# Two turned blocks of a scan moved from VectorE to ScalarE and GpSimd, and a routing stage laid out anew

## What was changed

In the scan, the fourth of the four turned steps of a unit (blocks 6 and 7) is no longer multiplied and added by VectorE. ScalarE scales both blocks by C out of PSUM into a new buffer, and GpSimd adds that buffer to `y_acc`, three units later in its order. In the routing stage the ranks move to bank 3 and the late logits to bank 4, the waits between ranks and placing that the shared bank needed go, the shared expert's second half runs three slots behind the choices (21 slots instead of 19), ScalarE scales w2 by one expert at a time in place of four large GpSimd products, and the tile table is begun in slot 18 and its products are issued in slot 19. Waits and names that only follow from this are left out below.

```diff
@@ -531,6 +532,7 @@
             STEPS = ((0, 1), (2, 3), (4, 5), (6, 7))
+            ON_DVE, ON_ACT = 3, 3
             BY_PE = len(STEPS)
@@ -595,6 +598,16 @@
                         act.activation(decay(k), tanh_z[:, k, :], ACT.Exp, scale=DA_HALF / SHARP).then_inc(decay_made, 1)
+
+                    def scale_y(j):
+                        b, n = j // N, j % N
+                        act.wait_ge(turned, BY_PE * j + ON_ACT + 1)
+                        wait(act, y_pooled, j - 1)
+                        for i, t in enumerate(STEPS[ON_ACT]):
+                            last = act.activation(scaled[j % 2][:, i * D:(i + 1) * D],
+                                                  bank[:, TURN + (BY_PE * j + ON_ACT) % 2, i * D:(i + 1) * D], ACT.Copy,
+                                                  scale=c_tok[:, b * TB + t, n:n + 1])
+                        last.then_inc(y_scaled, 1)
@@ -642,6 +655,8 @@
                             keep_gate(q)
+                        if j > 0:
+                            scale_y(j - 1)
                         if j + 1 < UNITS:
@@ -694,6 +711,16 @@
                         last.then_inc(xn2_made, 1)
+
+                    def add_scaled(j):
+                        b, n = j // N, j % N
+                        if n == 0:
+                            pool.wait_ge(acc_loaded[b % ACCS], 16 * (b // ACCS + 1))
+                        pool.wait_ge(y_scaled, j + 1)
+                        wait(pool, y_pooled, j)
+                        onto = y_acc[b % ACCS][:, 6:8, :]
+                        pool.tensor_tensor(onto, onto, scaled[j % 2][:].rearrange("p (t d) -> p t d", t=2), ALU.add)\
+                            .then_inc(y_pooled, 1)
@@ -712,17 +739,25 @@
                             times_dt(b + 1, n - 6)
+                        if j > 2:
+                            add_scaled(j - 3)
                         for g in group_at(j, ROOTED):
...
                             normalise(g)
+                    add_scaled(UNITS - 3)
                     add_square(UNITS - 2)
+                    add_scaled(UNITS - 2)
                     add_square(UNITS - 1)
+                    add_scaled(UNITS - 1)
...
                         pe.wait_ge(scanned, 2 * (j + 1))
-                        wait(pe, y_added, BY_PE * j + q - 1)
+                        if q == 1:
+                            wait(pe, y_scaled, j)
+                        else:
+                            wait(pe, y_added, ON_DVE * j + q - (1 if q > 1 else 0))
                         for i, t in enumerate(STEPS[q]):
@@ -847,14 +883,13 @@
                             add_y(j - 1, 2)
-                            add_y(j - 1, 3)
                         if n == 1 and b > 0:
...
                             keep_logits(g)
-                    for q in range(BY_PE):
+                    for q in range(ON_DVE):
                         add_y(UNITS - 1, q)
@@ -1412,6 +1448,7 @@
             tile_hot = [b2[0:COLS, (g % HOTS) * XT:(g % HOTS + 1) * XT] for g in range(GROUPS)]
+            tile_hot[HOTS:] = [xnT[0:COLS, k, 0:XT] for k in range(GROUPS - HOTS)]
             empty, ids_f = b2[:, 0:XT], b2[:, XT:2 * XT]
@@ -1464,7 +1501,8 @@
-            SLOTS_ALL = GROUPS + 3
+            BEHIND = 3
+            SLOTS_ALL = GROUPS + BEHIND + 2
             LATE_SLOTS = LATE * KS
@@ -1537,12 +1575,13 @@
                             store_late(e)
-                        if 0 <= s - 2 < GROUPS:
-                            store_xm(s - 2)
-                        if 2 <= s < GROUPS:
-                            load_xm(s)
-                        for q in range(KS * (s + 1), KS * (s + 2)):
-                            if q < GROUPS * KS:
+                        j = s - BEHIND
+                        if 0 <= j - 2 < GROUPS:
+                            store_xm(j - 2)
+                        if 2 <= j < GROUPS:
+                            load_xm(j)
+                        for q in range(KS * (j + 1), KS * (j + 2)):
+                            if HIDS <= q < GROUPS * KS:
                                 load_hid(q)
@@ -1561,12 +1600,6 @@
                         pool.tensor_tensor(off[:], minus_mean[:], rstd[:], ALU.mult).then_inc(off_made, 1)
-
-                    def scale_w2(m):
-                        k, e0, e1 = m // 2, (0, EH)[m % 2], (EH, E)[m % 2]
-                        rows_k = w2[:, k, :].rearrange("p (e d) -> p e d", e=E)[:, e0:e1, :]
-                        pool.tensor_tensor(rows_k, rows_k, wmul[:, k, e0:e1].unsqueeze(2).to_broadcast([P, e1 - e0, D]),
-                                           ALU.mult).then_inc(w_scaled, 1)
@@ -1601,15 +1634,13 @@
                                 rstds(n)
-                        if 0 <= s - 9 < 4:
-                            pool.wait_ge(w2_loaded, 16 * (1 + W2N))
-                            scale_w2(s - 9)
...
                         wait(pe, xnT_made, n)
+                        wait(pe, logits_kept, n)
                         for k in range(KD):
@@ -1620,25 +1651,23 @@
                             for k in range(KD):
-                                last = pe.matmul(bank[:, 3, i * (E + 1):i * (E + 1) + E], xnT[:, k, i * P:(i + 1) * P],
+                                last = pe.matmul(bank[:, 4, i * (E + 1):i * (E + 1) + E], xnT[:, k, i * P:(i + 1) * P],
                                                  gate[:, k, :], start=(k == 0), stop=(k == KD - 1))
...
                         wait(pe, rank_read, g)
-                        wait(pe, out_kept, g - 3)
-                        pe.matmul(bank[0:E, 7, 64 + g:65 + g], seen[g % 2][:, 0, :], ones[:, 0:1], start=True, stop=True)
+                        pe.matmul(bank[0:E, 3, 64 + g:65 + g], seen[g % 2][:, 0, :], ones[:, 0:1], start=True, stop=True)
                         if g == GROUPS - 1:
-                            pe.matmul(bank[0:E, 7, 65 + g:66 + g], seen[0][:, 0, :], ones[:, 0:1], start=True, stop=True)
-                        pe.matmul(bank[:, 7, 0:GT * E], earlier, taken[g % 2].rearrange("p i e -> p (i e)"),
+                            pe.matmul(bank[0:E, 3, 65 + g:66 + g], seen[0][:, 0, :], ones[:, 0:1], start=True, stop=True)
+                        pe.matmul(bank[:, 3, 0:GT * E], earlier, taken[g % 2].rearrange("p i e -> p (i e)"),
                                   start=True, stop=False)
-                        pe.matmul(bank[:, 7, 0:GT * E], ones[:], seen[g % 2][:].rearrange("p i e -> p (i e)"),
+                        pe.matmul(bank[:, 3, 0:GT * E], ones[:], seen[g % 2][:].rearrange("p i e -> p (i e)"),
                                   start=False, stop=True).then_inc(ranked, 1)
...
                         if h == 0:
-                            wait(pe, rank_read, min(g + 3, GROUPS))
                             wait(pe, out_kept, g)
@@ -1649,7 +1678,7 @@
                         pe.wait_ge(blocks_made, 1)
-                        wait(pe, logits_kept, LATE)
+                        wait(pe, rank_read, GROUPS)
                         pe.matmul(bank[0:COLS, 3, FULL:FULL + 2 * GROUPS + 1], same_expert, blocks_at[:], start=True, stop=True)
@@ -1683,29 +1712,34 @@
                     pe.wait_ge(earlier_made, 2)
+                    def place_tile(g):
+                        pe.wait_ge(tiles_hot, g + 1)
+                        pe.wait_ge(out_kept, g + 1)
+                        pe.matmul(bank[:, 5, 0:XT], ids_placed[g], tile_hot[g], start=(g == 0), stop=(g == GROUPS - 1))\
+                          .then_inc(tile_hot_read, 1)
+
                     for s in range(SLOTS_ALL):
+                        j = s - BEHIND - 1
                         for n in late_at(s, 1):
...
                             fc1(e)
-                        if s == GROUPS + 2:
-                            spread_blocks()
                         if 0 <= s - 3 < GROUPS:
...
                             place(s - 3, 1)
-                        if 0 <= s - 1 < GROUPS:
-                            fc2(s - 1, 0)
+                        if s == GROUPS + 1:
+                            spread_blocks()
+                        if s == GROUPS + 3:
+                            for g in range(GROUPS):
+                                place_tile(g)
+                        if 0 <= j < GROUPS:
+                            fc2(j, 0)
                         if s < GROUPS:
                             rank(s)
-                        if 0 <= s - 1 < GROUPS:
-                            fc2(s - 1, 1)
+                        if 0 <= j < GROUPS:
+                            fc2(j, 1)
                         for n in late_at(s, 2):
                             logits(n)
-                    pe.wait_ge(out_kept, GROUPS)
-                    for g in range(GROUPS):
-                        pe.wait_ge(tiles_hot, g + 1)
-                        pe.matmul(bank[:, 5, 0:XT], ids_placed[g], tile_hot[g], start=(g == 0), stop=(g == GROUPS - 1))\
-                          .then_inc(tile_hot_read, 1)
@@ -1744,6 +1778,14 @@
```

(88 more changed lines are left out.)

## What the kernel has to compute

```python
h = h * dA + (dt_t * x_t)[:, :, None] * B_t[:, None, :]      # for each step t; then a norm check on h
y = einsum('bdn,bn->bd', h, C_t) + D_param * x_t
x = x + y
xt = layernorm(x).reshape(-1, 256)
topk_w, topk_idx = top_k(softmax(xt @ gate_w.T), 3)          # topk_w then scaled to sum 1
a = gelu(g) * xh * geglu_mult                                # (xh, g) = xt @ fc1_w[e] + fc1_b[e]
y = sum over the 3 experts e of topk_w * (a @ fc2_w[e].T + fc2_b[e])
ys = (gelu(gs) * xs * s_geglu_mult) @ s_fc2_w.T + s_fc2_b    # the shared expert
out = x + y + ys
```

## Where the time went without the edit

| | before |
|---|---|
| time, median of three | 1680.57 us |
| profiled execution | 1683.1 us |
| its span | 1681.4 us |
| TensorE busy | 1416.6 us (84%) |
| VectorE busy | 1162.8 us (69%) |
| ScalarE busy | 974.5 us (58%) |
| GpSimd busy | 968.9 us (58%) |

### One profiled run, no edit

One profiled execution on the slowest core, in us unless ns is written; L12 is line 12 of the kernel. 1 busy time (PEld: TensorE's weight loads), 2 busy tenths in 40 slices (PEclk: granted clock), 3 DMA queues, 4 the chain that ended last, 5 costly groups with the idle time before them and its releaser, 6 DMA issues. The chain is left out here.

```text
span 1681.4 us, 25339 instructions
## 1 busy us (share of the span) xinstructions
PE 1416.6 (84%) x5868; PEld 908.3 (54%) x5868; DVE 1162.8 (69%) x2487; ACT 974.5 (58%) x1780; POOL 968.9 (58%) x861
## 2 busy tenths in 40 slices
PE   6883558888898898298689677999999999999995
PEld 3331445555455555166467564666666666666663
DVE  5663999999999999365755544446666666666665
ACT  6886758778877876267578672333333333333331
POOL 6886879789788785200300003666666666666662
PEclk9997558999999999698889987999999999999998
DMA  3754234674763652786667533243544544544554
GB/s 135 266 193 180 88 138 125 240 245 145 260 210 116 206 181 102 258 300 246 231 222 272 208 125 118 86 138 127 174 151 156 168 156 157 175 151 151 174 155 145
DMA packets 98876, 297.33 MB, mean 177 GB/s; under 512 B 18096, under 2 KB 19120, under 8 KB 98608
## 3 DMA queue, kind: packets, MB, share of 16 engines
q1 hardware_dynamic: 74512, 223.44, 38.5%
q0 software_dynamic: 19968, 54.55, 9.4%
q10 hardware_dynamic: 4256, 17.71, 2.9%
HBM read 183.98 MB, written 111.67 MB: 176 GB/s over the span
## 5 line engine op out<-in xcount | busy, mean ns | idle before, releaser
L2156 PE MATMUL bank<-arena_dt,xgT 128*128 x832 | 393.9, 596 | 0.1
L708 POOL TENSOR_TENSOR state<-arena_x,b_all 128x1024 f32<-128x1024 f32 x128 | 301.2, 2368 | 56.2 <-issue 43.0
L2121 POOL DMA_INDIRECT choice_out<-ye,ids x208 | 206.0, 990 | 163.1 <-DVE ye L2256 160.1
L809 DVE TENSOR_TENSOR_SCAN state<-bank,state 128x1024 f32<-128x1024 f32 x128 | 291.1, 2275 | 5.3 <-POOL state L708 4.9
L2242 DVE TENSOR_TENSOR hid<-bank,arena_x 128x512 f32<-128x512 f32 x208 | 143.8, 692 | 183.8 <-PE bank L2156 183.8
L2222 ACT ACTIVATE gluT<-bank 128x256 f32<-128x256 f32 x208 | 79.9, 384 | 321.4 <-PE bank L2165 319.8
L728 PE MATMUL bank<-ident,state 128*128 128x128 f32 x1024 | 185.9, 323 | 90.5 <-DVE y_acc L818 54.2
L728 PEld LDWEIGHTS bank<-ident,state 128*128 128x128 f32 x1024 | 154.7, 212 | 166.0 <-DVE state L809 105.8
L2112 POOL DMA_INDIRECT xg<-x_norm,tokens x208 | 202.6, 974 | 70.7 <-issue 61.0
L750 PE MATMUL bank<-arena_x,arena_dt 128*128 128x512 f32 x416 | 208.2, 624 | 24.3 <-ACT arena_dt L619 14.7
L2173 PE MATMUL bank<-arena_x,gluT 128*128 x832 | 213.9, 380 | 0.0
(11 more groups left out here) (216 smaller groups left out, 2137.7 us busy)
## 6 DMA issues: line engine op xcount, KB each, us to landing
b_all<-bc_rows SPq DMA_DIRECT2D x64, 512.0 KB, 4.4
hid_rows<-arena_dt SPq DMA_DIRECT2D x52, 512.0 KB, 5.2
hidr<-hid_rows SPq DMA_DIRECT2D x48, 512.0 KB, 4.6
y_in<-choice_out SPq DMA_DIRECT2D x32, 768.0 KB, 4.8
xin_in<-in_x SPq DMA_DIRECT2D x16, 512.0 KB
x_skip<-xin_in SPq DMA_DIRECT2D x16, 512.0 KB, 2.7
x_norm<-arena_x SPq DMA_DIRECT2D x16, 512.0 KB, 5.3
xm<-x_mid SPq DMA_DIRECT2D x16, 512.0 KB
```

The lines of the kernel that those rows point to most:

```text
L708: pool.tensor_tensor(state[j % STATES][:, :, here], gT4[:, :, b % KEEP, here], b_all[j % BUFS][:, here].unsqueeze(1).to_broadcast([P, KD, ...
L809: dve.tensor_tensor_scan(h, decay(k), h, 0.0, ALU.mult, ALU.add).then_inc(scanned, 1)
L2121: pool.indirect_dma_start(out=choice_out, out_offset=bass.IndirectOffsetOnAxis(ap=ids[:, j:j + 1], axis=0), in_=ye[c][:], in_offset=None). ...
L2156: last = pe.matmul(bank[:, 2 + s, :], xgT[s][:, k, :], w1[:, k, ds(e_no * (2 * F), 2 * F)], start=(k == 0), stop=(k == KD - 1))
```

## A guess before measuring

VectorE was taken to set the scan's pace, with the limit passing to GpSimd after the change. 1680.6 us less 6 in the scan and 15 in routing gave about 1660 us, range 1634 to 1678.

## On the chip

New time over old: 0.9967, so close to no change.

| | before | after |
|---|---|---|
| time, median | 1680.52 us (9 runs) | 1674.42 us (9 runs) |
| ratio after/before | | 0.9967, 95% interval 0.9956 to 0.9979 |
| span of the profiled execution | 1681.4 us | 1670.9 us |
| scan stage, first scan to first product of the routing stage | 525.6 us | 515.0 us |
| routing stage, up to the last write of `ids` | 331.0 us | 335.5 us |

The kernel became 6 us faster. The stages, taken from the timelines of the two profiled executions, say where: the scan stage gained 10.6 us and the routing stage lost 4.5. The rest of the 10.5 us between the two spans lies ahead of the scan (1.6 us) and in the expert stage and the hand-over to it (2.9 us). The spans are of one execution each, and differ by more than the medians do.

A forecast was written before the change was run, and what follows sets the result against it.

The forecast's parts named there:

- the net of 15 us for the routing stage: Routing stage: moving w2 to ScalarE and overlapping more of the tail, less two added slots, takes 15 us off.
- the price of a slot: Routing stage: a slot with late fc1 takes 18.3 us, one without about 15 instead of 19.
- The chain: Routing slot with late fc1: fc1, half a placing, hot rows, residual copy, shared product, rank, product in sequence, 18.3 us.
- The link that was off: Routing slot: the shared product behind ScalarE's residual copy, put at 3.7 us.
- the tail after the last rank: End of routing: shared work, placing and table, some 35 us, would overlap more, but two slots are added.
- The stall of w2: Routing: GpSimd's four w2 products delay VectorE and leave TensorE waiting 15.44 us; moving them to ScalarE frees about 12 us.
- GpSimd take over as the limit: Scan: GpSimd comes to about 8.05 us a unit against 8.09 before, so the pace hardly changes; 6 us off.
- only the first twelve units gain: Scan: only units ahead of normalising finished groups have room, about 0.6 us each.
- ScalarE's 6.9 us a unit: Scan: ScalarE, at 6.9 us a unit, gets 0.7 more and stays just under GpSimd's limit.

## Afterwards

### Why the prediction was wrong

**What was forecast and what came.** The forecast was a gain of 21 us, 6 of them in the scan and 15 in the routing stage. Measured was a gain of 6 (1680.52 to 1674.42 us). By the traces the scan gave 10.6 us, and the routing stage took 4.5 instead of giving 15. It is the scan that made the kernel faster: with the scan half of the change alone it took 1666.14 us, less than with both halves. The step that failed is the net of 15 us for the routing stage, and in it the price of a slot.

**The main cause.** The change moved ScalarE's copy of the residual rows into PSUM behind the first set of one-hot rows. Those rows wait for half of a placing on TensorE, and TensorE's shared product waits for the copy, so in every full slot placing, hot rows, copy and product ran one after the other. TensorE stood still before the shared product 14 times, 51.4 us in all, where it was 5.4 before the change. With the two put back into the old order and nothing else changed, the wait fell to 2.0 us, the routing stage from 335.5 to 278.8 us, and the kernel took 1617.97 us in place of 1674.42. The routing half had over 50 us to give (331.0 to 278.8), and one order on one engine held them back.

**The chain was seen and sized too short.** The prediction listed the chain's links and made a slot with late fc1 18.3 us and one without 15. At these prices the nine slots from rank 4 to rank 13 and the two behind them would take 194.7 us, against 211.4 before, a gain of 16.7. They took 20.0 and 17.2 us each, 214.2 in all, a loss of 2.8. These 19.5 us are as much as the whole net was off, from a gain of 15 to a loss of 4.5.

The link that was off is the shared product after the wait. It was put down at 3.7 us, as long as it takes in a busy stretch, and in seven of those nine slots it took 5.36 to 6.46: about 14 us more in all. Twelve of the 14 pauses of TensorE were followed by a granted clock of 0.50, and the same product took 3.62 us at 1.00 where the pause was gone. The chain also left out the turning and gate logits of the late groups, about 6 us in four of the nine slots. The two slots that have neither the slow product nor this work took 17.7 us, a little under the price. The two slots without fc1 had the same pause, 5.38 us for the product, and a wait of 0.98 us ahead of the placing.

**First slots and tail cancel, and the prediction did not work that out.** It did not mention the first four slots, which gained 21.9 us when the shared work left them. It said that the tail after the last rank, put at some 35 us, overlaps more, but that two slots are added. The tail grew from 43.0 to 66.7 us: four groups of shared work now follow the slot of the last rank, where it was one, and the first of them still go through the same chain. That the two nearly cancel (23.7 against 21.9 us) is luck, and so these two terms do not show in the net.

**The stall of w2 went, but not for the reason given.** The slot of 31.9 us is gone, and some 13 us with it, about as forecast. The prediction gave this to moving the products off GpSimd. With them back on GpSimd, and all else as after the change, the kernel took 1674.02 us: the small VectorE operations are held up for 3 us each as before, but TensorE waits only 1.36 us ahead of its rank. So the rest of the change is enough to make VectorE's delay harmless. The likely reason is the laying apart, ranks in a bank of their own and shared work three slots behind: TensorE's placings waited 42.5 us for VectorE's work on the ranks before the change, and not at all after it. That part was not tried by itself, and with w2 on GpSimd only slots of 20 us were measured; whether it holds at 16 us a slot, with less slack, stays open.

**The scan was right in mechanism.** The forecast had GpSimd take over as the limit at nearly the old pace, with a 128x512 add of 1.25 us, and only the first twelve units gain, 0.6 us each. The add measured 1.28 us, and from 400 to 500 us GpSimd went to 97.07 of 100 us busy and VectorE from 99.73 to 90.65. The first twelve units gained 8.2 us, 0.7 each, the 48 behind them 0.6 us in all, and the last four 1.8, which the forecast left out. The gain was undersized: 10.6 us for 6 by the traces, and 13 us with the scan half alone (1666.14 against 1679.34). ScalarE's 6.9 us a unit was read too high (79.03 of 100 us busy makes 6.4), which changes nothing in the sum. With the add on 16 of its 512 columns the scan stage fell by 19.1 us more, to 495.9, so the add is what holds it there. By the Trainium skill, GPSIMD Engine Reference, section "Elementwise — side-by-side cycle accounting", such an operation takes about 2.6 cycles per element at 1.2 GHz; from 1278 ns at 512 columns and 2372 at 1024 it is 2.14 ns, or 2.56 such cycles, so the trace agrees. It is not so for every product here: the four of w2, 7680 columns in 13.62 us, come to 1.77 ns, or 2.13 such cycles.

### What to carry to other kernels

When work is moved to run behind other work, look at each engine's own order, not at the waits alone: an operation that another engine needs soon must not stand behind one that waits for that same engine. A work list taken apart in this way should be summed over the whole stage, each slot with all that runs in it and the first and last ones too, before a net is claimed. And before an engine is relieved, add up the busy time of the engine that takes the work: here GpSimd was already busy for about 6.7 of the 8.1 us of a scan unit, and the add of 1.28 us filled it.

### What the runs showed of the hardware

A pause can cost TensorE more than its length: after 3.7 us of standing still, the same sixteen products took 5.36 us at a granted clock that began at 0.50, against 3.62 us at 1.00 without the pause. It is not so every time: behind twelve of 14 such pauses the clock was 0.50 for a time, and behind two it stayed at 1.00 and the products took 3.69. What sets the two apart is not shown.

VectorE operations of 12 columns, 0.17 us long elsewhere, took 3.0 to 3.5 us beside GpSimd products of about 3.4 us, each held up for about one product; a cast between them took 0.16. By the Trainium skill, SBUF — State Buffer, section "Who interferes with whom", a VectorE copy and a GpSimd operation can shut each other out for the whole instruction through ports that they share; the copy of 3.18 us agrees with that.
